# One DMA queue for both output stores or two, and three activation casts issued at another place, in an attention and feed-forward layer on eight cores

## The diff under test

Three things change in the program that each engine gets. The store of the odd row block (`vtok`, semaphore `O2`) is issued by SyncE (`Y`) instead of GpSimd (`G`); the store of the even block stays on GpSimd. The cast for the first tile of stage B is emitted before the tail of the last layer norm of stage A. The two casts for the first tile of the second half are emitted before the last part of the second layer norm of the first half. The three dictionaries that keep the tokens are made once, ahead of the loop over halves.

```diff
     def dmaO(dst, src, deps=(), sem="O"):
-        return E.op("G", lambda e, d=dst, s_=src: e.dma_start(d, s_), deps, 16, sem, True)
+        eng = "G" if sem == "O" else "Y"
+        return E.op(eng, lambda e, d=dst, s_=src: e.dma_start(d, s_), deps, 16, sem, True)
...
+    a_cast = {}
+    a_epi = {}
+    b_cast = {}
...
-        a_cast = {}
-        a_epi = {}
...
+        if n_b[half]:
+            src2 = sap(x1h, [[8192, 128], [1, 2048]])
+            b_cast[0] = SS(lambda e, s_=src2: e.copy(xcast[:, :], s_),
+                           (x1slot_ready[0], x1slot_ready[1], xcast_free), 1)
+            xcast_free = b_cast[0]
         if n_a[half]:
             a_epi_tail(half * 4 + n_a[half] - 1)
...
-        b_cast = {}
...
             b_epi1(L)
             b_epi2a(L)
+            if half + 1 < n_halves:
+                a_cast[(4, 0)] = mk_acast(4, 0)
+                a_cast[(4, 1)] = mk_acast(4, 1)
             b_epi2b(L)
```

## The program it belongs to

```python
x = _layernorm(x + attn(x))       # 16 heads of 64, chunks of 256 tokens, x: (8, 2048, 1024)
x = _layernorm(x + ffn(x))

# attn: within each chunk
scores = einsum('bhnqd,bhnkd->bhnqk', qc, kc) * scale
scores = scores * lam[None, :, :, None, :]
out = softmax(scores) @ vc ; return out @ Wout.T + bout

# ffn: only expert 7, weighted by its router probability
probs = softmax(xf @ Wr.T)
h = gelu(xf @ W1[7] + b1[7])      # 1024 -> 4096
y = (h @ W2[7] + b2[7]) * probs[:, 7:8]
```

## Where the time went without the edit

| what | value |
|---|---|
| time, median of 2 runs | 1500.62 us (1498.88 to 1502.37) |
| time of the profiled execution | 1497.9 us |
| its span, slowest core | 1496.3 us |
| spans of the cores | 1488.7 to 1496.3 us |
| granted TensorE clock, mean | 0.80 |
| PE busy | 1113.6 us (74%) |
| DVE busy | 510.7 us (34%) |
| ACT busy | 402.2 us (27%) |
| POOL busy | 61.4 us (4%) |
| idle before PE, released by the casts of stage B (L966) | 17.8 us, 2 times |
| idle before PE, released by a cast of stage A (L549) | 15.5 us, 1 time |

### Profiler output for the unedited kernel

The page is one execution under the profiler, slowest core; times in us unless marked ns, Lnnn a source line. Parts: engine busy times, 40 slices in busy tenths (PEclk is TensorE's granted clock), DMA queues, the critical chain, the costliest instruction groups (busy, mean ns, idle before and its releaser), DMA issues.

```text
span 1496.3 us, 17011 instructions; the slowest of 8 cores (1488.7 to 1496.3 us)
## 1 busy us (share of the span) xinstructions
PE 1113.6 (74%) x6308; PEld 596.3 (40%) x6308; DVE 510.7 (34%) x801; ACT 402.2 (27%) x725; POOL 61.4 (4%) x118
## 2 busy tenths in 40 slices
PE   4343776877787598979886778787777598969793
PEld 0222512425152165646453415233251365636461
DVE  0344172472736502021112272654727402030303
ACT  2000240332414132232321241423324222222221
POOL 0112800000000000000000000000000000000000
PEclk9999956868586698979898857768685798969696
DMA  0566999910000520000035000000003100000001
GB/s 4 93 85 89 152 134 126 242 66 15 1 29 0 158 82 0 1 29 1 3 113 180 29 0 29 0 29 1 14 24 146 57 1 1 1 29 1 29 1 56
DMA packets 22757, 76.76 MB, mean 51 GB/s; under 512 B 3036, under 2 KB 3068, under 8 KB 19478
## 3 DMA queue, kind: packets, MB, share of 16 engines
q0 software_dynamic: 16272, 41.95, 15.8%
q1 hardware_dynamic: 6406, 33.73, 6.7%
HBM read 84.05 MB, written 25.17 MB: 73 GB/s over the span
## 4 chain that ended last, share of the span: by engine, by line
PE 49%; DVE 19%; issue 9%; DMA 9%; PEldq 6%; ACT 5%; PEld 1%; DVEq 0%; SPq 0%; ACTq 0%; POOLq 0%; POOL 0%
PE ps L213 49%; DVE rTbf L744 13%; PEldq L245 5%; DMA stag<-wqkv 3%; DMA xf<-x 2%; DMA out<-vtok 1%; PEld ps L213 1%; DVE xT L996 1%; DMA stag<-wout 1%; DVE aoT L761 1%; ACT vtok L682 1%; DVE kTs L654 1%; ACT L1023 1%; DVE xf L854 1%; ACT xT L586 1%
## 5 line engine op out<-in xcount | busy, mean ns | idle before, releaser
L213 PE MATMUL ps<-xT,w1a 128*128 128x256 bf16 x2048 | 290.5, 292 | 24.2 <-ACT er L1023 24.2
L213 PE MATMUL ps<-rot,hT 128*128 128x512 bf16 x1024 | 264.5, 387 | 17.9 <-DVE stzb L462 17.9
L213 PEld LDWEIGHTS ps<-xT,w1a 128*128 128x128 bf16 x2048 | 213.2, 105 | 112.9 <-issue 32.7
L744 DVE RECIPROCAL rTbf<-ps 1x256 bf16<-1x256 f32 x128 | 210.8, 1700 | 90.9 <-PE ps L213 90.0
L1061 ACT ACTIVATE hT<-ps,b1col 128x256 bf16<-128x256 f32 x256 | 120.9, 474 | 316.5 <-PE ps L213 316.2
L996 DVE CAST xT<-ps 128x512 bf16<-128x512 f32 x32 | 21.4, 689 | 350.0 <-PE ps L213 343.3
L213 PEld LDWEIGHTS ps<-rot,hT 128*128 128x128 bf16 x1024 | 101.2, 99 | 94.9 <-issue 23.4
L213 PE MATMUL ps<-xT,rot 128*128 128x256 bf16 x1024 | 132.0, 299 | 0.0
L213 PEld LDWEIGHTS ps<-xT,rot 128*128 128x128 bf16 x1024 | 108.9, 107 | 24.2 <-issue 3.3
L720 ACT ACTIVATE eT<-ps,cconst 128x512 bf16<-128x512 f32 x128 | 87.9, 688 | 88.2 <-PE ps L213 88.2
L213 PE MATMUL ps<-eT,onesbf 128*1 128x256 bf16 x256 | 71.6, 380 | 29.1 <-ACT eT L720 22.7
(11 more groups left out here) (102 smaller groups left out, 665.6 us busy)
## 6 DMA issues: line engine op xcount, KB each, us to landing
rot<-w2img SPq DMA_DIRECT2D x16, 1024.0 KB, 13.8
xf<-x SPq DMA_DIRECT2D x16, 512.0 KB, 3.5
w1a<-w POOLq DMA_DIRECT2D x32, 256.0 KB, 25.8
w2img<-w POOLq DMA_DIRECT2D x32, 256.0 KB, 77.8
rot<-rotimg SPq DMA_DIRECT2D x8, 1024.0 KB, 4.7
stag<-wqkv POOLq DMA_DIRECT2D x24, 256.0 KB, 3.8
out<-qT POOLq DMA_DIRECT2D x8, 512.0 KB, 2.9
out<-vtok POOLq DMA_DIRECT2D x8, 512.0 KB, 2.9
```

The costliest lines, as they stand in the source:

```text
L213: return e.matmul(o, l, r, start=s_, stop=la, skip_group_check=True)
L744: e.reciprocal(rTbf(c0, 256), pk(6 + par, 0, 256, 0, 1)),
```

## Expected

At the seams between stages the wait that ends last was taken to count, no engine being busy for long. 22 - 4.6 + 0 for the store = +17.4 us, about 1518 us, 8 times in 10 between 1509 and 1527.

## Timing with the edit

New time over old: 1.0076, so slower.

| | before | after the change |
|---|---|---|
| median time | 1501.01 us (10 runs) | 1513.08 us (11 runs) |
| profiled execution | 1497.9 us | 1514.2 us |
| span of its slowest core | 1496.3 us | 1512.6 us |
| granted TensorE clock, mean | 0.80 | 0.80 |

The ratio is 1.0076, 95% interval 1.0062 to 1.009: the kernel became 0.0076 x 1501 = 11.4 us slower. The medians are over all runs; the ratio leaves out the runs in the chip's slower state, in which the cores of one die got a lower clock, so it is not quite the quotient of the medians.

A forecast was written before the change was run, and what follows sets the result against it.

The forecast's parts named there:

- Reload held back: Seam between the halves: rot's reload, queued behind moved stores on SyncE, starts about 824 us, whole about 852; 22 us more.
- Early casts: Two entries to stage B: transposes ready earlier, copies to xT still behind the layer-norm tail; about 2.3 us gained each, 4.6 together.
- Early casts at the seam: Seam between the halves: the 15.52 us PE waited for the cast are no gain, since the reload ends last.
- Store on either queue: Odd block's store itself: takes about as long from SyncE as from GpSimd; counted 0, within 2 us.
- rival of a reload at 220 GB/s: Seam: reload nearer 220 GB/s than 320, taking 38 us, kernel about 1531 us; slower by over 2% had chance 0.10.

## Looking back

### Why the prediction was right, and where its sizes were off

The kernel became 11.4 us slower, 1513.08 us where it had been 1501.01. The main cause: with the odd block's store on SyncE, the 8 MB reload of `rot` for the second half stands behind the last two of those stores in SyncE's order. In the kernel before, the reload's eight DMAs went out between 763.5 and 808.2 us, under the last tile's matmuls. In the changed kernel all of them go out from 824.47 us, and PE idles 28.71 us until they have landed. The stretch from the last product of the first half to the first Q product of the second, the seam, grew from 21.1 to 43.0 us. With the store moved alone the same stretch was 42.9 us and the kernel took 1515.25 us; with the casts moved alone it was 19.1 us and 1499.11 us; with the whole change, but the two stores ahead of the reload put back on GpSimd, it was 18.9 us and 1486.15 us. With only the very last store put back it was 35.2 us and 1503.0 us. The length of the seam follows the time at which the reload can start.

Point by point:

- **Reload held back, predicted +22 us: measured +21.9 us.** The forecast took the start of the reload at 824 us and its length from the like load of W2 (27 us of transfer, 2 us before). It started at 824.47 us and the first Q product came 28.9 us later, so the mechanism and both terms held. That the sum came out so exactly is luck in part: 824 + 29 is 853 and not the 852 of the forecast, and the first Q product before came at 831.01 us and not at 830; the two slips cancel. The issuing engine waits for a DMA's semaphores before it issues the next one, so two independent transfers were put in sequence. This is what the Trainium skill says in "DMA: Bandwidth & Descriptors", section "Anatomy of one DMA — SWDGE (gpsimd) path": any semaphore wait happens on the issuing sequencer, not in the DMA engines. The section is about GpSimd's path, and this sentence of it about DMA engines as such. The trace agrees for SyncE: the DMA engines moved nothing from 815 to 822 us while the loads stood in SyncE's queue; the products that they wait for had ended by 811.43 us.
- **Early casts, predicted 2.3 us per entry to stage B, 4.6 in all: measured 1.0 and 0.6 us, 1.6 in all.** The step that failed is the size put on the copies to `xT`. The forecast rightly had them stand behind the layer norm's tail on DVE, but gave no terms for its 2.3 us, and that wait alone gives back 1.0: the first copy began 10.0 us after the last bias product of stage A before the change and 9.0 after. More would have come only if the second copy had followed at once, since its group was transposed. It did not. The first copy started at 519.19 us, and the second waited 0.84 us and started at 520.71, when PE had done the next transposes (520.02 to 520.60). In this program a matmul's count is posted by the next counting matmul or by a drain (the helper `mm`), so DVE learns of the second group only when PE has done the third, and PE does the third only after the first copy. The four copies therefore kept their pace, and the gain was the 1.0 us of the first.
- **Early casts at the seam, predicted no gain: measured none, while the reload ends last** (43.0 us with them, 42.9 without). Where it doesn't, they were worth 2.0 us (a seam of 21.1 us, then 19.1 with the casts moved alone). The 15.52 us that PE waited for the cast were mostly not the cast's: with it early, PE waits for ACT's copy to `xT`, which stands behind the square root of the last layer norm.
- **Store on either queue, predicted 0 within 2 us: measured -8.8 us outside the seam.** This is the term that was mis-sized most, and the forecast gave no reason for its 0. Stage B shrank by 5.4 us over both halves, 4.9 of them in the two third tiles, and the end of the program by 3.4. The store's queue is the cause: with the store moved alone stage B took 285.0 and 285.8 us and the end 20.6, with the casts moved alone 288.2, 288.9 and 24.1, about as before the change. The traces show three parts:
  - Feeding the next block in stage B. DVE must see the block of `vtok` stored before it writes the next one into it, and PE waits for that. From DVE's last write to the issue it took 0.55 us on GpSimd and 0.07 us on SyncE, and from the issue to landing 2.9 and 2.7 us. That is some 0.7 us sooner, and so DVE no longer waited 0.69 us for this store, only for the even block's (lines below). The Trainium skill, "DMA: Bandwidth & Descriptors", section "Specifications", states about 1 us to the first byte for GpSimd's path and about 0.6 us for SyncE's; the trace agrees in the direction, with these 2.9 and 2.7 us to landing, and has the time to the issue on top.
  - TensorE's clock behind that wait. From its first W1 product to the next tile's, the third tile of stage B took 78.2 us before and 75.8 us after (medians of the cores, first half). Only 0.7 us of these 2.4 is the store: the first product that needs DVE's result came 13.3 us after the tile's first W1 product, and then 12.6.
  - The end of the program. From the last bias product to the end it was 24.0 and then 20.6 us. Of these 3.4 us some 2.0 lie behind the last store's landing: from there to the end of the span it took 7.1 us with GpSimd as its issuer and 5.2 with SyncE.

DVE's write of an odd block in the third tile's stretch, core 7 before and core 5 after the change:

```profile
673.77 1.28 DVE L1120 SCALAR_TENSOR_TENSOR vtok<-ps,p,x1h 128x1024 f32<-128x1024 f32 x1 [0.69 <-DMA out<-vtok]
...
677.92 1.28 DVE L1126 SCALAR_TENSOR_TENSOR vtok<-ps,p,x1h 128x1024 f32<-128x1024 f32 x1
```

The clock's part shows in PE's timeline. Before the change, core 7, third tile:

```profile
675.21 1.86 PE L213 MATMUL ps<-rot,hT 128*128 128x512 bf16 x4 [4.02 <-DVE stzb L462]
676.87 1.91 PE L213 MATMUL ps<-xT,w1a 128*128 128x256 bf16 x8
678.58 1.91 PE L213 MATMUL ps<-rot,hT 128*128 128x512 bf16 x4
680.28 1.30 PE L213 MATMUL ps<-xT,w1a 128*128 128x256 bf16 x8
681.42 1.03 PE L213 MATMUL ps<-rot,hT 128*128 128x512 bf16 x4
```

After the change, core 5, the same products:

```profile
679.36 1.86 PE L214 MATMUL ps<-rot,hT 128*128 128x512 bf16 x4 [3.33 <-DVE stzb L466]
681.02 1.63 PE L214 MATMUL ps<-xT,w1a 128*128 128x256 bf16 x8
682.49 1.03 PE L214 MATMUL ps<-rot,hT 128*128 128x512 bf16 x4
```

Four products of 512 columns take 1.86 to 1.91 us at the lower clock (1.2 GHz) and 1.03 us at the full one (2.4 GHz). PE comes out of the wait at the lower one in both; it is at the full one again after 5 to 6 us before and after 3 us in the changed kernel. The granted clock by stretches, before (from, to; length; busy of PE, PEld, DVE, ACT, POOL; granted clock; DMA share; GB/s):

```profile
675.20:681.20 6.00, 5.99 (x22) 3.06 (x23) 2.95 (x7) 0.95 (x2) 0.00 (x0) 0.53 0.01 3
681.20:687.20 6.00, 6.00 (x43) 4.01 (x41) 0.00 (x0) 1.42 (x3) 0.00 (x0) 1.00 0.00 0
```

and after:

```profile
679.30:685.30 6.00, 5.94 (x30) 3.42 (x31) 2.95 (x7) 0.95 (x2) 0.00 (x0) 0.76 0.01 3
685.30:691.30 6.00, 6.00 (x45) 4.19 (x43) 0.00 (x0) 1.90 (x4) 0.00 (x0) 1.00 0.00 0
```

In those first 6 us the clock lacked 0.47 x 6 = 2.8 us of work before and 0.24 x 6 = 1.4 us after, 1.4 us apart. With the 0.7 us of the store that makes 2.1 of the tile's 2.4 us. Why full speed comes back earlier stays open. The length of PE's wait doesn't decide it: core 5 is the one core on which the wait got shorter (3.33 us). On the other seven it got longer, 4.75 to 5.20 us where it had been 3.99 to 4.41, because PE was done sooner with the 32 products before it, and yet full speed came back earlier there too. Core 0 of the changed kernel, where before it had been 6.53 us for the 32 products and a wait of 3.99 us:

```profile
659.58 5.08 PE L214 MATMUL ps<-xT,w1a 128*128 128x256 bf16 x32 [0.89 <-ACT er L1029]
669.50 1.87 PE L214 MATMUL ps<-rot,hT 128*128 128x512 bf16 x4 [4.84 <-DVE stzb L466]
...
672.83 1.03 PE L214 MATMUL ps<-rot,hT 128*128 128x512 bf16 x4
```

That full speed came back sooner goes with the store's queue: in this tile it did so with the store moved alone on seven of eight cores, and with the casts moved alone on one. But no run changed that wait alone.

The sum: 21.9 - 1.6 - 8.8 = +11.5 us, beside 11.4 measured, where 22 - 4.6 + 0 = +17.4 was forecast. The direction and the large term were right. The total came out 6 us lower because the store's place on the path was priced at nothing, partly made up by casts priced too high. So a part of the closeness is luck: with the casts sized rightly alone, the forecast would have been 9 us off and not 6. The rival of a reload at 220 GB/s, for a result over 2% slower, didn't come: from 824.4 to 853.4 us the DMA engines moved 330 GB/s on average. The Trainium skill's "Issuing engines are not separate DMA queues" ("DMA: Bandwidth & Descriptors") says that DMAs of all issuers share the same 16 engines and interleave, so that another issuer saves only the time that the sequencer needs to initiate the DMA, usually small. On the shared engines the trace agrees: with one store back on GpSimd, that 512 KB store took 13.2 us to land beside SyncE's reload, where alone it took 2.9. On what the issuer is worth the measurement decides, and it says more: with a wait standing ahead of the reload on SyncE, the choice of an issuer for two stores cost 22 us.

### What to carry to other kernels

Before a DMA is moved to another issuing engine, list what that engine issues next and when each of those could start: a store that waits for the end of the computation holds back every prefetch behind it. Move the instances that have nothing urgent behind them and leave the others. With two of the eight stores of the odd block left on GpSimd, +11.4 us turned into -14.4 us here, with the same code otherwise. And when a cast or copy is moved ahead of a wait, look at what its consumer waits for next, since here a wait of 8.88 us that went was followed by one of 9.00 us on another engine.

### What the runs showed of the hardware that was not expected

- SyncE began to issue a store 0.07 us after the DVE instruction that made its data had ended, GpSimd 0.55 us after it. At the end of the program, the last store issued by GpSimd was followed by 10.0 us until the span's end (1486.27 to 1496.3), the last one issued by SyncE by some 7.8 us (1504.8 to 1512.6). The store itself landed after 2.9 and 2.7 us of this. What fills the last 7.1 and 5.2 us, the traces don't show.
- A 512 KB store landed 2.7 to 2.9 us after its issue on an idle DMA system, and 7.8 us after it beside the last reloads; one that GpSimd issued 13.6 us after the reload had begun took 13.2 us.
- The same 8 MB reload took 28.9 us with one store issued just ahead of it and one on GpSimd, and 35.4 us with three stores among its transfers. The two more stores are 1.0 MB, some 3.5 us at the 300 GB/s of that stretch, so about half of the 6.5 us is their bytes; the rest is the lower rate, 300 where it was 330 GB/s. Why it was lower stays open.
